# First-layer product tiles padded to 1280 bytes, adjacency ring of four tiles in place of eight

## The chip, the cores and the metric

One core of one Trainium2 chip runs the whole program. The metric is device time in microseconds (us) from one launch; lower is better. Engines are called TensorE (PE in the rows; PEld is its weight load), VectorE (DVE), ScalarE (ACT), GpSimd (POOL) and SyncE (SP, which here only issues DMA loads). SBUF is the on-chip working memory, PSUM the accumulators that TensorE writes.

## The reference, cut to what matters

x is 8192 x 256, adj is 8192 x 8192 with about 0.2% of its entries and the diagonal not zero, weight is 256 x 256.

```python
h = jnp.maximum(_layernorm(x), 0.0)
ba = jnp.maximum(jnp.sign(h), 0.0)
x = x + jax.nn.relu(adj @ (ba @ jnp.sign(weight).T))       # layer 1
h = jnp.maximum(_layernorm(x), 0.0)
head = (adj > 0).astype(adj.dtype)
head = head / jnp.maximum(jnp.sqrt(jnp.sum(head * head, -1, keepdims=True)), 1e-12)
inc = adj + head
x = x + (inc @ h) / jnp.sum(inc, -1, keepdims=True)        # layer 2
```

Both layers multiply the whole adjacency matrix (268 MB) by 256 columns, so it is read from HBM twice.

## The kernel before

**Tiling.** The 8192 output rows are cut into 16 groups (G) of 512 rows, the 8192 summed rows into 64 tiles of 128. A batch is two of these tiles for one group: 128 partitions x 1024 numbers, 512 KB, one DMA. A group has 32 batches (NB), a layer 512.

**Start.** x (transposed) is loaded in 16 pieces, turned into 0 or 1 on VectorE and multiplied by the signs of the weights; ScalarE writes the products into `xw` (`xw_and_ones`), 64 tiles of 256 columns and two columns of ones, from which the row sums of adj come out of the same matmul. This takes about 49 us. The first four adjacency batches are loaded in that time.

**Layer 1** (`group1`, `batch1`, `split1`). SP loads batches into `adj` (`adj_ring`), a ring of SLOTS slots. For each batch ScalarE copies it rounded to fp32r into `hi` (`hi_ring`, four slots, `split_hi`, L300), VectorE subtracts and writes the rest into `lo` (`lo_ring`, four slots, `split_lo`, L501), and TensorE multiplies both parts by two tiles of `xw`: eight matmuls for hi (L778) and eight for lo (L784), with 128 columns of adj as the stationary and the 258 columns of a product tile as the moving operand. The number of nonzeros of each row is counted beside this: a Sign mask on ScalarE in three batches of four (L305), a comparison on VectorE in the fourth (L515, or L523 in a group's first), and a sum of the masks on VectorE (L534). While a group runs, VectorE and ScalarE also do the layer norm of the group before (L554 to L616 and L324 to L334), and ScalarE's queue stores x1 and h_low and loads the next x.

**Layer 2** (`group2`, `make_inc`). VectorE builds inc from adj (L660, L666), ScalarE and GpSimd split it into hi and lo, TensorE multiplies with 512 columns of inc as the moving operand (L832, L838). `h_rest`, the low part of h, lies packed in the memory of `xw`, which layer 1 has finished with.

**What sets the order.** Each engine runs a list written out by hand, and semaphores hold it where data or a buffer is missing. A load of batch k waits for the batch that had the slot before, k - SLOTS: in layer 1 for its lo split and its mask, in layer 2 for its second sum:

```python
for k in range(SLOTS, K1):
    slot_free1(k - SLOTS)
    load_adj(k // NB, k % NB)
...
    sp.wait_ge(inc_ready, JB * (g * NB + b - SLOTS + 1))
    load_adj(g, b)
```

`split_hi` waits for the load (`adj_in`) and for a free slot of `hi` (`parts_free`, which TensorE counts up after a batch).

Of the kernel before, what the change touches and what calls it, by code (L numbers as in the profile page):

```python
# [1 line left out]

# [6 lines left out]
F32R = mybir.dt.float32r  # L23
# [4 lines left out]
P = 128  # L28
TILES = 4
GW = TILES * P  # L30
JB = 2
BATCH = JB * GW
SLOTS = 8
PARTS = 4
MASKS = 4
INCS = 2
# [6 lines left out]
def two_layers(nc, x, x_t, adj_p, w_t, out):  # L43
    N, D = x.shape
    KD = D // P
    J = N // P
    G = N // GW
    NB = J // JB
    K1 = G * NB
    LOADS = NB // SLOTS  # L50
    assert D == 2 * P and G % XTS == 0 and NB == 32 and NB % SLOTS == 0 and TILES * D == BATCH

# [12 lines left out]
    with ExitStack() as ctx:  # L65
        def sb(name, shape, dt=F32):
            return ctx.enter_context(nc.sbuf_tensor(name, shape, dt))

        def sem(name):
            return ctx.enter_context(nc.semaphore(name))  # L70

        hhi = sb("h_high", [P, J, D], F32R)
        xw = sb("xw_and_ones", [P, J, D + 2], F32R)
        adj = sb("adj_ring", [P, SLOTS, BATCH])
        hi = sb("hi_ring", [P, PARTS, BATCH], F32R)
        lo = sb("lo_ring", [P, PARTS, BATCH], F32R)
# [46 lines left out]
        xw_stored = sem("xw_stored")  # L123
        adj_in = [sem(f"adj_in{s}") for s in range(SLOTS)]
        hi_ready = sem("hi_ready")
# [43 lines left out]
        def acc1(q, t, a, b):  # L169
            return ps[:, 4 * q + t, a:b]  # L170
# [48 lines left out]
        def landed(g, b):  # L219
            return 16 * (g * LOADS + b // SLOTS + 1)  # L220

        @block.sync
        def _(sp):
            sp.dma_start(w_raw, wt_v).then_inc(w_in, 16)

            def load_adj(g, b):
                sp.dma_start(adj[:, b % SLOTS, :], adj_p[bass.ds((g * NB + b) * P, P), :]
                             ).then_inc(adj_in[b % SLOTS], 16)
# [503 lines left out]
        def _(pe):  # L732
            mm = nc.tensor.matmul
# [36 lines left out]
            def batch1(g, b, q):  # L770
                k = g * NB + b
                if k == NB - 2:
                    pe.wait_ge(xw_stored, G)
                pe.wait_ge(hi_ready, k + 1)
                for j in range(JB):
                    for t in range(TILES):
                        at = j * GW + t * P
                        mm(acc1(q, t, 0, D + 2), hi[:, b % PARTS, at:at + P], xw[:, JB * b + j, :],  # L778
                           start=b == 0 and j == 0, stop=False, skip_group_check=True)
                pe.wait_ge(lo_ready, k + 1)  # L780
                for j in range(JB):
                    for t in range(TILES):
                        at = j * GW + t * P
                        ins = mm(acc1(q, t, 0, D + 2), lo[:, b % PARTS, at:at + P], xw[:, JB * b + j, :],  # L784
                                 start=False, stop=False, skip_group_check=True)
                ins.then_inc(parts_free, 1)

# [11 lines left out]
            def group1(g, q, chain=True, reuse=True):  # L799
                pe.wait_ge(acc_free, g + 1)  # L800
                if reuse:
                    pe.wait_ge(norm_taken, g - 1)
                for b in range(NB):
                    if g and b == 2:
                        add_counts(g - 1, 1 - q)
                    batch1(g, b, q)
                    if chain and b == 20:
                        turn_norms(g - 1, 1 - q)
# [108 lines left out]
```

## Time and profile before

| | us |
|---|---|
| median of 3 runs (lowest 2452.43, highest 2453.34) | 2453.26 |
| the profiled execution, its own time | 2453.39 |
| its span, first to last instruction | 2451.7 |
| PE busy | 2428.0 (99%) |
| DVE busy | 2248.9 (92%) |
| ACT busy | 1501.8 (61%) |
| POOL busy | 1255.6 (51%) |

Busy time is the union of an engine's instructions, waits not counted. A matmul's duration in the rows is longer than the distance to the next one, since matmuls overlap in the pipeline; the distance is read from the starts. The granted TensorE clock is full in the whole span.

### The profile page before, as it was taken

Reading aid. Unit: us, or ns where it says so; the run is one execution under the profiler, and the core shown is the slowest. Engines: PE = TensorE matmul, PEld = TensorE weight load, DVE = VectorE, ACT = ScalarE, POOL = GpSimd, SP = SyncE. Lnnn points to the kernel's source line nnn. Section 1 sums busy time; section 2 is a strip of 40 time slices with the busy share of each in tenths; the row PEclk is TensorE's granted clock in tenths of the full one; section 3 lists DMA queues with packets and bytes.
Section 4 is the critical chain, followed back from the end, with each engine's and each line's share of the span. In section 5 each row is a group of like instructions: output and inputs, shape, how many; then the busy total and the mean of one; then the engine's idle time right before and its main releaser. Section 6 shows DMA issues by size and latency. Waiting matters only on the chain.

```text
span 2451.7 us, 40040 instructions
## 1 busy us (share of the span) xinstructions
PE 2428.0 (99%) x14704; PEld 2169.1 (88%) x14704; DVE 2248.9 (92%) x3648; ACT 1501.8 (61%) x1572; POOL 1255.6 (51%) x540
## 2 busy tenths in 40 slices
PE   7999999999999999999999999999999999999999
PEld 4999999999999999978888888888888888888887
DVE  5999999999999999999999999999999999999996
ACT  5899999999999999844334344334433434433443
POOL 3000000000000000089888898888888888888887
PEclk9999999999999999999999999999999999999999
DMA  7889888888988888987666666666666666656662
GB/s 265 297 294 301 300 300 300 298 300 298 300 299 300 297 299 298 328 295 231 203 202 212 196 214 208 197 218 204 210 206 202 212 196 210 211 197 218 199 206 94
DMA packets 204245, 601.66 MB, mean 245 GB/s; under 512 B 18384, under 2 KB 66832, under 8 KB 204048
## 3 DMA queue, kind: packets, MB, share of 16 engines
q1 hardware_dynamic: 152080, 545.59, 67.1%
q10 hardware_dynamic: 51968, 53.52, 6.7%
q8 instruction: 115, 1.88, 0.3%
q14 instruction: 82, 0.67, 0.1%
HBM read 574.36 MB, written 24.67 MB: 244 GB/s over the span
## 4 chain that ended last, share of the span: by engine, by line
PE 96%; ACT 1%; DVE 1%; DMA 1%; issue 1%; POOL 0%; ACTq 0%; DVEq 0%; SPq 0%; POOLq 0%
PE ps L832 38%; PE ps L778 19%; PE ps L784 19%; PE ps L838 19%; ACT hi_ring L300 1%; PE ps L873 1%; DMA x_group<-x_t 0%; PE ps L738 0%; ACT inc_ring L305 0%; DMA inc_ring<-x_t 0%; PE ps L746 0%; DVE h_group L493 0%; POOL h_lo L283 0%; DVE ps L660 0%; DVE inc_ring L666 0%
## 5 line engine op out<-in xcount | busy, mean ns | idle before, releaser
L289 POOL TENSOR_TENSOR lo_ring<-inc_ring,hi_ring 128x1024 fp32r<-128x1024 f32 x512 | 1233.6, 2411 | 1162.5 <-ACT hi_ring L421 1156.6
L421 ACT ACTIVATE hi_ring<-inc_ring 128x1024 fp32r<-128x1024 f32 x512 | 543.6, 1062 | 838.3 <-PE ps L838 640.3
L832 PE MATMUL ps<-hi_ring,h_high 128*128 128x512 f32 x2044 | 796.8, 390 | 2.1 <-ACT hi_ring L421 2.1
L832 PE MATMUL ps<-hi_ring,xw_and_ones 128*128 128x512 f32 x2044 | 795.4, 389 | 0.0
L666 DVE TENSOR_TENSOR inc_ring<-adj_ring,ps 128x512 f32<-128x512 f32 x1024 | 658.2, 685 | 83.0 <-POOL lo_ring L289 81.2
L501 DVE TENSOR_TENSOR lo_ring<-adj_ring,hi_ring 128x1024 fp32r<-128x1024 f32 x512 | 626.2, 1226 | 55.4 <-ACT hi_ring L300 53.8
L660 DVE SCALAR_TENSOR_TENSOR ps<-adj_ring,ps 128x512 f32<-128x512 f32 x1024 | 659.5, 690 | 0.4 <-DVE ps L559 0.2
L300 ACT ACTIVATE hi_ring<-adj_ring 128x1024 fp32r<-128x1024 f32 x512 | 537.4, 1053 | 69.0 <-PE ps L784 60.9
L778 PE MATMUL ps<-xw_and_ones,hi_ring 128*128 128x258 f32 x4096 | 577.3, 283 | 0.0
L784 PE MATMUL ps<-xw_and_ones,lo_ring 128*128 128x258 f32 x4096 | 573.0, 282 | 0.0
L838 PE MATMUL ps<-lo_ring,h_high 128*128 128x512 f32 x2044 | 547.0, 389 | 0.7 <-POOL lo_ring L289 0.6
L778 PEld LDWEIGHTS ps<-xw_and_ones,hi_ring 128*128 128x128 f32 x4096 | 526.5, 189 | 0.0
L784 PEld LDWEIGHTS ps<-xw_and_ones,lo_ring 128*128 128x128 f32 x4096 | 525.4, 189 | 0.0
L832 PEld LDWEIGHTS ps<-hi_ring,h_high 128*128 128x128 f32 x2044 | 383.7, 188 | 81.8 <-issue 2.6
L838 PEld LDWEIGHTS ps<-lo_ring,h_high 128*128 128x128 f32 x2044 | 383.3, 188 | 81.8 <-POOL lo_ring L289 2.4
L832 PEld LDWEIGHTS ps<-hi_ring,xw_and_ones 128*128 128x128 f32 x2044 | 383.7, 188 | 79.2
L305 ACT ACTIVATE inc_ring<-adj_ring 128x1024 uint8<-128x1024 f32 x384 | 399.3, 1040 | 0.0
L534 DVE TENSOR_TENSOR inc_ring<-inc_ring 128x512 uint16<-128x512 uint16 x496 | 209.6, 423 | 2.1 <-ACT inc_ring L305 2.0
L515 DVE TENSOR_SCALAR inc_ring<-adj_ring 128x1024 uint8<-128x1024 f32 x112 | 77.2, 690 | 0.2 <-issue 0.2
L694 DVE SCALAR_TENSOR_TENSOR x_group<-ps,inv_degree,x_group 128x256 f32<-128x256 f32 x64 | 26.6, 478 | 33.1 <-PE ps L873 20.6
L329 ACT ACTIVATE h_group<-x_group,ln_shift,inv_root 128x256 f32<-128x256 f32 x60 | 35.2, 587 | 0.0
L310 ACT ACTIVATE xw_and_ones<-ps 128x1024 fp32r<-128x1024 f32 x16 | 16.4, 1025 | 26.2 <-PE ps L746 26.2
(81 smaller groups left out, 329.2 us busy)
## 6 DMA issues: line engine op xcount, KB each, us to landing
adj_ring<-adj_packed SPq DMA_DIRECT2D x1024, 512.0 KB, 4.4
x_group<-x ACTq DMA_DIRECT2D x16, 512.0 KB, 8.7
x_scratch<-x_group ACTq DMA_DIRECT2D x16, 512.0 KB, 6.6
x_group<-x_scratch ACTq DMA_DIRECT2D x16, 512.0 KB, 5.1
hlo_scratch<-h_lo ACTq DMA_DIRECT2D x15, 512.0 KB, 4.8
out<-x_group ACTq DMA_DIRECT2D x15, 512.0 KB, 5.4
xw_and_ones<-hlo_scratch ACTq DMA_DIRECT2D x7, 1024.0 KB, 10.0
inc_ring<-x_t SPq DMA_DIRECT2D x8, 512.0 KB, 5.2
```

The costliest lines, as they stand in the source:

```text
L289: nc.gpsimd.tensor_tensor(lo[:, s, :], inc[:, s % INCS, :], hi[:, s, :].bitcast(F32), ALU.subtract).then_inc(lo_ready, 1)
L300: nc.scalar.activation(hi[:, b % PARTS, :], adj[:, b % SLOTS, :], ACT.Copy).then_inc(hi_ready, 1)
L305: nc.scalar.activation(masks[:, b % MASKS, :], adj[:, b % SLOTS, :], ACT.Sign).then_inc(act_masked, 1)
L421: nc.scalar.activation(hi[:, b % PARTS, :], inc[:, b % INCS, :], ACT.Copy).then_inc(hi_ready, 1)
L501: nc.vector.tensor_tensor(lo[:, b % PARTS, :], adj[:, b % SLOTS, :], hi[:, b % PARTS, :].bitcast(F32), ALU.subtract).then_inc(lo_ready, 1)
L534: nc.vector.tensor_tensor(total, total, masks[:, b % MASKS, :].bitcast(U16), ALU.add).then_inc(counted, 1)
L660: nc.vector.scalar_tensor_tensor(out=u_ps(k, j), in0=adj[:, b % SLOTS, tiles[j]], scalar=0.0, in1=norm_ps(q), op0=ALU.is_gt, op1=ALU.mult) ...
L666: nc.vector.tensor_tensor(inc[:, b % INCS, tiles[j]], adj[:, b % SLOTS, tiles[j]], u_ps(k, j), ALU.add).then_inc(inc_ready, 1)
L778: mm(acc1(q, t, 0, D + 2), hi[:, b % PARTS, at:at + P], xw[:, JB * b + j, :], start=b == 0 and j == 0, stop=False, skip_group_check=True)
L784: ins = mm(acc1(q, t, 0, D + 2), lo[:, b % PARTS, at:at + P], xw[:, JB * b + j, :], start=False, stop=False, skip_group_check=True)
L832: mm(acc2_t(q, f), part[:, JB * b + j, at:at + P], hi[:, b % PARTS, j * GW:(j + 1) * GW], start=b == 0 and j == 0 and part is hhi, stop=Fa ...
L838: ins = mm(acc2_t(q, f), hhi[:, JB * b + j, f * P:(f + 1) * P], lo[:, b % PARTS, j * GW:(j + 1) * GW], start=False, stop=False, skip_group ...
```

## The change

Each of the 64 product tiles takes 320 numbers (1280 bytes) of a partition in place of 258 (1032 bytes); the matmuls read the same 258. The 16 KB per partition that this takes comes from the adjacency ring, which keeps four slots of 4 KB.

```diff
-SLOTS = 8
+SLOTS = 4
+XW_ROW = 320
...
-        xw = sb("xw_and_ones", [P, J, D + 2], F32R)
+        xw = sb("xw_and_ones", [P, J, XW_ROW], F32R)
...
-                        mm(acc1(q, t, 0, D + 2), hi[:, b % PARTS, at:at + P], xw[:, JB * b + j, :],
+                        mm(acc1(q, t, 0, D + 2), hi[:, b % PARTS, at:at + P], xw[:, JB * b + j, 0:D + 2],
...
-                        ins = mm(acc1(q, t, 0, D + 2), lo[:, b % PARTS, at:at + P], xw[:, JB * b + j, :],
+                        ins = mm(acc1(q, t, 0, D + 2), lo[:, b % PARTS, at:at + P], xw[:, JB * b + j, 0:D + 2],
```

The list of instructions of every engine stays as it is. What changes is what a load waits for. These are SP's first adjacency loads before, at the end of the start stage (L227 is `load_adj`, L231 the load of a piece of x; a semaphore in brackets is waited for ahead of the load):

```order
L227 DMA adj_ring<-adj_packed 128x1024
L231 DMA inc_ring<-x_t 128x2x512 [waits binary_ready] x2
L227 DMA adj_ring<-adj_packed 128x1024
L231 DMA x_group<-x_t 128x2x512 [waits binary_ready] x2
L227 DMA adj_ring<-adj_packed 128x1024 x5
L227 DMA adj_ring<-adj_packed 128x1024 [waits counted,lo_ready]
L227 DMA adj_ring<-adj_packed 128x1024 [waits act_masked,lo_ready] x3
L227 DMA adj_ring<-adj_packed 128x1024 [waits lo_ready]
```

And the same place after, where these lines have the numbers L215 and L219:

```order
L215 DMA adj_ring<-adj_packed 128x1024
L219 DMA inc_ring<-x_t 128x2x512 [waits binary_ready] x2
L215 DMA adj_ring<-adj_packed 128x1024
L219 DMA x_group<-x_t 128x2x512 [waits binary_ready] x2
L215 DMA adj_ring<-adj_packed 128x1024
L215 DMA adj_ring<-adj_packed 128x1024 [waits counted,lo_ready]
L215 DMA adj_ring<-adj_packed 128x1024 [waits act_masked,lo_ready] x3
L215 DMA adj_ring<-adj_packed 128x1024 [waits lo_ready]
```

The load that waits for the first count and the first lo split is batch 8's before and batch 4's after; from there on every load waits for the batch four back in place of eight back, in both layers.

## Rows read from the trace of the kernel before

**Rows 1.** Two stretches: us, busy PE, PEld, DVE, ACT, POOL, clock, DMA share, GB/s.

```profile
60.00:1030.00 970.00, 970.00 (x8137) 969.31 (x8136) 914.38 (x1478) 900.97 (x989) 0.00 (x0) 1.00 0.89 300
1100.00:2400.00 1300.00, 1300.00 (x5797) 1077.62 (x5796) 1199.90 (x1959) 524.21 (x504) 1143.30 (x475) 1.00 0.64 207
```

**Rows 2.** Timeline of PE: start, us, engine, line; layer 1.

```profile
49.30 1.19 PE L778 MATMUL ps<-xw_and_ones,hi_ring 128*128 128x258 f32 x8
...
449.74 1.13 PE L778 MATMUL ps<-xw_and_ones,hi_ring 128*128 128x258 f32 x8
450.71 1.11 PE L784 MATMUL ps<-xw_and_ones,lo_ring 128*128 128x258 f32 x8
...
457.37 0.88 PE L778 MATMUL ps<-xw_and_ones,hi_ring 128*128 128x258 f32 x6
...
1034.25 1.11 PE L784 MATMUL ps<-xw_and_ones,lo_ring 128*128 128x258 f32 x8
```

**Rows 3.** Waits of ACT, DVE, SP, 100 to 1000 us: total, times, longest.

```profile
ACT hi_ring L300 <- PE ps L784: 56.6, 73, 0.9
...
DVE lo_ring L501 <- ACT hi_ring L300: 43.4, 72, 1.3
...
SPq L227 <- DVE lo_ring L501: 510.2, 453, 3.0
```

**Rows 4.** Timeline of ACT, DVE, SP around one batch, and DVE's first count.

```profile
444.27 1.05 ACT L300 ACTIVATE hi_ring<-adj_ring 128x1024 fp32r<-128x1024 f32 x1
...
452.39 1.05 ACT L300 ACTIVATE hi_ring<-adj_ring 128x1024 fp32r<-128x1024 f32 x1
...
446.59 1.22 DVE L501 TENSOR_TENSOR lo_ring<-adj_ring,hi_ring 128x1024 fp32r<-128x1024 f32 x1
...
447.84 2.35 SPq L227 DMA_DIRECT2D adj_ring<-adj_packed  x2
...
49.49 0.69 DVE L523 TENSOR_SCALAR inc_ring<-adj_ring 128x1024 uint8<-128x1024 f32 x1
```

**Rows 5.** Loads in 412:438, 438:474, 474:500, 500:535 (median to landing); two busy rows.

```profile
adj_ring<-adj_packed SPq DMA_DIRECT2D x15, 512.0 KB, 5.3
...
adj_ring<-adj_packed SPq DMA_DIRECT2D x18, 512.0 KB, 4.7
...
adj_ring<-adj_packed SPq DMA_DIRECT2D x15, 512.0 KB, 6.5
...
adj_ring<-adj_packed SPq DMA_DIRECT2D x17, 512.0 KB, 4.4
...
412.00:438.00 26.00, 26.00 (x222) 25.95 (x221) 26.00 (x43) 23.34 (x24) 0.00 (x0) 1.00 0.90 316
438.00:474.00 36.00, 36.00 (x303) 36.00 (x302) 32.80 (x56) 34.28 (x40) 0.00 (x0) 1.00 0.88 285
```

**Rows 6.** Matmuls of layer 1, mean ns: all; tile 0's; ns min/median/max.

```profile
L778 PE MATMUL ps<-xw_and_ones,hi_ring 128*128 128x258 f32 x4096 | 577.3, 283 | 0.0
L784 PE MATMUL ps<-xw_and_ones,lo_ring 128*128 128x258 f32 x4096 | 573.0, 282 | 0.0
...
L778 PE MATMUL ps<-xw_and_ones,hi_ring 128*128 128x258 f32 x4 | 0.7, 285 | 0.0
...
L784 PE MATMUL ps<-xw_and_ones,lo_ring 128*128 128x258 f32 x4 | 0.6, 282 | 0.0
...
L784 PE MATMUL ps<-xw_and_ones,lo_ring x3739: 277/282/291, 100.1 to 999.9; 128*128 128x258 f32 x197
```

**Rows 7.** Timeline of PE in layer 2.

```profile
1500.38 1.07 PE L838 MATMUL ps<-lo_ring,h_high 128*128 128x512 f32 x4
...
1503.10 1.07 PE L838 MATMUL ps<-lo_ring,h_high 128*128 128x512 f32 x4
1504.01 0.39 PE L832 MATMUL ps<-hi_ring,h_high 128*128 128x512 f32 x1
```

**Rows 8.** Loads in layer 2, 1100 to 2400 us: count, size, median us to landing.

```profile
adj_ring<-adj_packed SPq DMA_DIRECT2D x475, 512.0 KB, 4.2
```

## The prediction

> **What bounds the kernel now.** I read the busy time by stretches first, to see which engine has no idle time in which layer. In layer 1 (60 to 1030 us) TensorE is busy all of its 970.00 us, VectorE 914.38 and ScalarE 900.97: 94% and 93%. In layer 2 TensorE is full as well, and VectorE stands at 92% [rows 1]. So TensorE sets the pace in both layers, and in the first two other engines are close behind it.
>
> Then the timeline of TensorE. Layer 1 begins at 49.30 us, and its last eight of 8192 matmuls begin at 1034.25 and end their issue at about 1035.2 [rows 2]. That is 986 us for 512 batches: 1.926 us a batch, 7.70 us for four, 61.6 us for a group of 32, and 120.4 ns from one matmul to the next.
>
> Then the list of waits. ScalarE's hi copies do not wait for data there. VectorE's lo splits wait for ScalarE in only 72 of 468 cases, 43.4 us in all. The loads are what waits: SP holds 453 of them, for 510.2 us in all, until a lo split has freed the slot [rows 3]. So today the eight slots are refilled early and the data lies ready long before it is used.
>
> How close a four-slot ring comes is read from one batch. Batch 16 of the seventh group: its hi copy begins at 444.27, its lo split at 446.59 and takes 1.22; 0.03 us after that, at 447.84, SP issues the load that was waiting for this slot [rows 4]. TensorE reads that hi at 449.74 and that lo at 450.71 [rows 2]: the rings of parts run 4.4 and 2.9 us ahead.
>
> **The change, part by part.** It adds and removes no instruction. It moves where the 64 product tiles lie, and it makes every adjacency load wait for the batch four back instead of eight back.
>
> *The wait of the loads.* With four slots the load issued at 447.84 is the one for batch 20. ScalarE ran that batch's hi copy at 452.39, 4.55 us later [rows 4], and TensorE needs it at 457.37 [rows 2]. A load takes 4.4 to 4.7 us from issue to landing in the quieter stretches and 5.3 to 6.5 us in those behind the group's end, where x, x1 and h_low move as well [rows 5]. So the load is no longer hidden by the ring, only by the lead of the parts rings.
>
> What matters is the turn of one slot: load, hi copy, lo split, load again. It may take 7.70 us (four batches). The hi copy takes 1.05 and the lo split 1.22 [rows 4]; for the three handoffs I put 0.2 (one of them is the 0.03 above, the others an estimate of the same order). Between hi copy and lo split there is VectorE's queue: batch 16 waited 446.59 - 445.32 = 1.27 us; the cases in which VectorE itself waits for ScalarE pay 0 [rows 3, 4]. With less lead ScalarE gets ahead less, so I take 0.4 for this.
> - First 26 us of a group: TensorE is fed by a VectorE without any idle time (26.00 of 26.00 us) [rows 5]. Load 5.3 to 6.5; at most four can stand in the queue now, so I take 5.6, nearer the low end. 5.6 + 1.05 + 1.22 + 0.2 + 0.4 = 8.47: 0.77 over, and 26/7.70 = 3.4 turns lose 2.6 us.
> - Other 35.6 us: load 4.4 to 4.7, taken as 4.55. 4.55 + 2.87 = 7.42: 0.28 under, and 4.6 turns give back 1.3 us at most.
>
> Net 1.3 us a group that the lead cannot hold. The chain between the layers runs in 15 of 16 groups; I add 0.3 us a group for work of ScalarE and VectorE that now stands behind a late load in order (the Sign mask and chain steps behind the hi copy; count, statistics and h_low behind the lo split), an estimate of a tenth of the 3.2 us that VectorE idles in the quiet stretch (36.00 - 32.80) [rows 5]. 1.6 x 15 = **+24 us**. Ends: nothing, if load and VectorE's wait both take the low value (5.3 + 2.47 = 7.77 and 4.4 + 2.47 = 6.87, which balances); and with loads of 6.5 and 4.7 and a wait of 1.27 throughout, 2.54 us over in 3.4 turns and 0.74 over in 4.6: 12.0 x 15 = +180 us. Queued behind a waiting load are only later loads, which need later batches.
>
> *The start.* Slot 0 is freed when the first count is done, at 49.49 + 0.69 = 50.18 [rows 4]. A load from there lands by about 54.9, its hi copy is done by 56.1, and TensorE comes to batch 4 at 49.30 + 4 x 1.926 = 57.0. Nothing.
>
> *Layer 2.* There a slot is free when the second sum of its batch is written, and VectorE comes back three batches later. A batch takes 1503.10 - 1500.38 = 2.72 us [rows 7], so 8.2 us stand against a load of 4.2 [rows 8]. Nothing; the landing time would have to double.
>
> *The phase.* A padded row is 1280 bytes = 5 x 256; an unpadded one is 1032 = 4 x 256 + 8, so today tile n begins 8n bytes into 256, and tile 0 alone (and 32) begins as all will after. In layer 1 a matmul's recorded duration has a mean of 283 (hi) and 282 ns (lo), and runs from 277 to 291 for the same 258 columns [rows 6]. Tile 0's four matmuls of one half-batch average 285, of the other 282 [rows 6]; 30.87 us on, tile 32 prints the same two rows. So the nearest rows say +1 ns on the mean, 8192 x 1.0 = +8 us of TensorE time. Bounds: all matmuls at the quickest, 282.5 - 277 = 5.5 ns, -45 us; all at the slowest, +8.5 ns, +70 us. In layer 2, where all operands begin alike, four matmuls of 512 columns take 1504.01 - 1503.10 = 0.91 us [rows 7], 227.5 ns each for 213.3 of streaming at the 2.4 GHz that the full granted clock means [rows 1]: equal phase does not remove the 13 ns on top. Layer 1 has the same: 120.4 - 107.5 = 12.9. I take +8 us on TensorE; but a group that the loads stretch by 1.6 us hides 0.5 of that, 8/16, completely, so it adds 0.
>
> [...]
>
> Sum: 2453.4 (the profiled execution, 0.1 us above the median of the three runs; its span is 2451.7) + 24 + 0 + 0 + 0 = **2477 us**.
>
> **The rivals.**
> 1. *Faster: the equal phase settles at the quick end.* If all matmuls ran like the quickest (277), a group would need 512 x 5.5 ns = 2.8 us less, 58.8, and VectorE's 94.3% of 61.6 = 58.1 lets it. The ring must turn in 7.35 us, which only the low ends allow (6.87 in the quiet part). Half of the gain left: 16 x 1.4 = 22 us, 2431 us. For it: matmuls differ by 14 ns, and something about the addresses must cause it. Against: tile 0. It decides once the mean in layer 1 falls below about 281 ns and no wait for loads appears.
> The Trainium skill, "SBUF — State Buffer", section "Specifications (TRN2)", says that the memory is read in 16-byte lines and that every new line costs. Every odd tile begins 8 bytes into one today, so by the page this rival gains weight; tile 0, which is aligned, is not quicker in the trace.
> 2. *No change: the lead of 2.9 to 4.4 us swallows the bursts* and both turns balance as in the low ends, with the phase at the mean: 2453 us. For it: TensorE never waits now and VectorE idles 3.2 us in the quiet 36. Against: the first 26 us of a group have no idle time.
> 3. *Much slower: loads of 6.5 us and VectorE's full queue* through the first part, 2.54 x 3.4 = 8.6 us, against 1.3 given back: 7.3 x 15 = 110, 2563 us. Against: the long landings come when several loads are issued closely, which four slots prevent.
> 4. *Only the phase counts, as tile 0*: 2453.4 + 8 = 2461 us.
>
> **How the numbers follow.** Chances: forecast 0.50, rival 1 0.17, rival 2 0.13, rival 3 0.10, rival 4 0.10. Predicted is the forecast's 2477. The range leaves out half of rival 1's lower side and most of rival 3: 2436 to 2530; the forecast's own range is 2462 to 2510. About 0.2% (5 us) is what a measurement tells from no change. Faster 0.17 (rival 1), same 0.13 (rival 2), slower 0.70 (forecast, rivals 3 and 4).
>
> **What the profile of after would show.** Waits of ScalarE's hi copies for the adjacency DMA, none today; TensorE waiting for hi or lo in the first half of groups, its busy share in layer 1 about 97%; layer 1 some 1010 us long; SP's waits no longer ahead of need; layer 2 to the microsecond as now. The matmuls' mean duration in layer 1 tells the phase: 283 to 284 by tile 0. The prediction fails if that mean moves by more than 2 ns, or if landings drop well under 5 us once only four loads are open.

## The result, and the profile after

The changed kernel takes 2535.01 us (median of 4 runs, 2531.25 to 2536.53) against 2452.91 for the kernel before (4 runs on the same chip): ratio 1.0332, interval 1.0315 to 1.035. It is slower by 82 us, where the prediction had +24 and a range that ended at 2530.

In the changed kernel every line of these stages has the number of before less 12: hi copy L288, Sign mask L293, lo split L489, layer-1 matmuls L766 and L772, load L215, layer-2 matmuls L820 and L826.

First the two stretches, which answer to [rows 1] (the second begins later, since layer 1 ends later); columns as there.

```profile
60.00:1030.00 970.00, 944.05 (x7574) 917.73 (x7573) 857.09 (x1375) 841.46 (x919) 0.00 (x0) 1.00 0.85 277
1200.00:2400.00 1200.00, 1200.00 (x5352) 994.69 (x5351) 1106.08 (x1806) 483.66 (x465) 1052.29 (x438) 1.00 0.64 207
```

In layer 1 TensorE is no longer full (944 of 970), and 7574 matmuls run where 8137 did, 7% fewer; ScalarE and VectorE have fallen with it (841 and 857), so no engine is full. The busy share, 97%, tells less than the count: a matmul's row lasts 283 ns and the next one starts after 120, so a short stall hides inside it. In layer 2 TensorE still is, and the clock is full in both. The timeline of PE, against [rows 2] and [rows 7]:

```profile
47.80 1.21 PE L766 MATMUL ps<-xw_and_ones,hi_ring 128*128 128x258 f32 x8
...
1109.44 1.22 PE L772 MATMUL ps<-xw_and_ones,lo_ring 128*128 128x258 f32 x8
...
1578.22 1.07 PE L826 MATMUL ps<-lo_ring,h_high 128*128 128x512 f32 x4
...
1580.94 1.07 PE L826 MATMUL ps<-lo_ring,h_high 128*128 128x512 f32 x4
```

Layer 1 lasts from 47.80 to about 1110.7: 1062.9 us against 986.1, +76.8. A batch of layer 2 takes 1580.94 - 1578.22 = 2.72 us as before. Nearly the whole difference of the two profiled executions (2531.25 - 2453.39 = 77.9) lies in layer 1. From the starts of its 8192 matmuls, where a gap is what lies between two starts: gaps over 140 ns add up to 75.9 us beyond 120 ns each (before 4.8), and the other gaps average 120.48 ns (before 119.76): 71.1 + 8192 x 0.72 ns = 77.0.

The list of waits, 100 to 1000 us, columns as in [rows 3]:

```profile
ACT hi_ring L288 <- DMA adj_ring<-adj_packed: 114.2, 124, 4.0
DVE lo_ring L489 <- ACT hi_ring L288: 96.5, 146, 2.3
PEld ps L772 <- DVE lo_ring L489: 32.2, 90, 1.1
PEld ps L766 <- ACT hi_ring L288: 15.1, 18, 1.6
```

ScalarE, which never waited for a load, now does so 124 times; VectorE waits behind it, and TensorE behind VectorE. The chain that ended last, 60 to 1030 us, by line, tells it in one row. After:

```profile
by line: DMA adj_ring<-adj_packed 29.6%; issue 22.6%; ACT hi_ring L288 13.3%; DVE lo_ring L489 11.1%; ACT inc_ring L293 8.1%; DVE inc_ring L522 4.8%; PE ps L772 2.0%; ACT h_group L317 1.7%; PE ps L766 1.7%; DVE inc_ring L503 1.0%; ACT h_hig
```

And before:

```profile
by line: PE ps L778 48.5%; PE ps L784 48.2%; ACT hi_ring L300 1.4%; ACT inc_ring L305 0.7%; issue 0.4%; ACT h_group L329 0.2%; PE ps L790 0.2%; PE ps L795 0.1%; ACT h_high L334 0.1%; ACTq L361 0.1%; ACTq L399 0.0%; ACTq L337 0.0%; ACTq L345
```

Before, the chain is TensorE from end to end. After, it goes round the ring: load, hi copy, lo split, next load ("issue", 22.6%, is time in which the view shows nothing that was waited for). And it holds the Sign mask (L293, 8.1%), for which the prediction's turn had no term; the count (L522, 4.8%) stands in what it called VectorE's queue.

One turn shows why. The load of batch 19 of the seventh group is the first of these SP rows; its landing time (last column) is that of the narrow stretch 475.0 to 475.1 alone:

```profile
475.06 0.33 SPq L215 DMA_DIRECT2D adj_ring<-adj_packed  x1
...
adj_ring<-adj_packed SPq DMA_DIRECT2D x1, 512.0 KB, 4.7
```

So it landed at about 479.8. The timeline of ACT at that time, in a row without idle time:

```profile
479.19 1.04 ACT L288 ACTIVATE hi_ring<-adj_ring 128x1024 fp32r<-128x1024 f32 x1
480.14 1.04 ACT L293 ACTIVATE inc_ring<-adj_ring 128x1024 uint8<-128x1024 f32 x1
481.09 0.59 ACT L317 ACTIVATE h_group<-x_group,ln_shift,inv_root 128x256 f32<-128x256 f32 x1
481.58 1.04 ACT L288 ACTIVATE hi_ring<-adj_ring 128x1024 fp32r<-128x1024 f32 x1
```

The landed batch lies 1.8 us until ScalarE has done the hi copy and the mask of the batch before and a step of the layer norm; its own hi copy is the last row. VectorE is then already waiting (0.80 us) for it:

```profile
482.73 1.23 DVE L489 TENSOR_TENSOR lo_ring<-adj_ring,hi_ring 128x1024 fp32r<-128x1024 f32 x1 [0.80 <-ACT hi_ring L288]
```

The lo split ends at 483.96 and the slot's next load goes out at 483.98: a turn of 8.92 us where 7.70 was to be held. Over all turns of groups 3 to 16, from the start, landing and end of each event in the trace, mean us (first part: the last 4 and first 10 batches of a group, the rest: its other 18):

| | load | landed to hi | hi | hi to lo | lo | lo to load | turn |
|---|---|---|---|---|---|---|---|
| predicted, first part | 5.6 | 0 | 1.05 | 0.4 | 1.22 | 0.2 | 8.47 |
| measured, first part | 5.26 | 0.45 | 1.05 | 0.62 | 1.22 | 0.10 | 8.71 |
| predicted, rest | 4.55 | 0 | 1.05 | 0.4 | 1.22 | 0.2 | 7.42 |
| measured, rest | 4.59 | 0.68 | 1.05 | 0.47 | 1.22 | 0.03 | 8.04 |
| measured, all | 4.88 | 0.58 | 1.05 | 0.53 | 1.22 | 0.06 | 8.33 |

Four slots at 8.33 us a turn give a batch every 2.08 us, 66.6 us for a group of 32; the groups behind the second take 64.5 to 69.9 us (before 61.63). That the sum meets the pace proves little, since in a ring that is always in use it must; which of its terms are to blame is for the experiments. What a landed batch waits for can be read at once: of the 444 landings 145 found ScalarE idle and waited 0.05 us, 187 found it in a Sign mask (0.65 us), 95 in the hi copy of an older batch (1.19 us) and 17 in a step of the layer norm. The lead is gone: TensorE takes a batch's lo 0.46 us after it is written on average (before 3.19).

### The profile page after: what moved, and what is told of

It is laid out like the page before. It is cut to its first block, busy times and chain, and to the rows that moved or that the text cites. A ratio compares the mean times of both kernels' runs of the same rounds, so it can differ in the third digit from the quotient of the medians.

```text
span 2529.5 us, 40040 instructions
## 1 busy us (share of the span) xinstructions
PE 2475.6 (98%) x14704; PEld 2188.0 (86%) x14704; DVE 2256.7 (89%) x3648; ACT 1507.4 (60%) x1572; POOL 1256.1 (50%) x540
## 4 chain that ended last, share of the span: by engine, by line
PE 57%; DMA 13%; ACT 10%; issue 10%; DVE 9%; POOL 0%; ACTq 0%; DVEq 0%; SPq 0%; POOLq 0%
PE ps L820 36%; PE ps L826 18%; DMA adj_ring<-adj_packed 13%; ACT hi_ring L288 5%; DVE lo_ring L489 5%; ACT inc_ring L293 3%; DVE inc_ring L522 2%; PE ps L772 1%; ACT h_group L317 1%; PE ps L766 1%; DMA inc_ring<-x_t 1%; PE ps L861 1%; DVE inc_ring L503 0%; ACT h_high L322 0%; PE ps L726 0%
## 5 line engine op out<-in xcount | busy, mean ns | idle before, releaser
L820 PE MATMUL ps<-hi_ring,h_high 128*128 128x512 f32 x2044 | 797.7, 390 | 3.8 <-ACT hi_ring L409 3.8
L820 PE MATMUL ps<-hi_ring,xw_and_ones 128*128 128x512 f32 x2044 | 796.1, 389 | 0.0
L489 DVE TENSOR_TENSOR lo_ring<-adj_ring,hi_ring 128x1024 fp32r<-128x1024 f32 x512 | 626.0, 1223 | 125.3 <-ACT hi_ring L288 123.1
L288 ACT ACTIVATE hi_ring<-adj_ring 128x1024 fp32r<-128x1024 f32 x512 | 536.3, 1051 | 143.9 <-DMA adj_ring<-adj_packed 136.3
L772 PE MATMUL ps<-xw_and_ones,lo_ring 128*128 128x258 f32 x4096 | 592.3, 287 | 16.0 <-DVE lo_ring L489 10.8
L766 PE MATMUL ps<-xw_and_ones,hi_ring 128*128 128x258 f32 x4096 | 582.9, 285 | 14.3 <-ACT hi_ring L288 14.2
L772 PEld LDWEIGHTS ps<-xw_and_ones,lo_ring 128*128 128x128 f32 x4096 | 528.1, 191 | 39.9 <-DVE lo_ring L489 36.9
L826 PE MATMUL ps<-lo_ring,h_high 128*128 128x512 f32 x2044 | 546.7, 389 | 0.3 <-POOL lo_ring L277 0.3
L766 PEld LDWEIGHTS ps<-xw_and_ones,hi_ring 128*128 128x128 f32 x4096 | 529.0, 191 | 19.6 <-ACT hi_ring L288 18.8
L820 PEld LDWEIGHTS ps<-hi_ring,h_high 128*128 128x128 f32 x2044 | 384.2, 188 | 83.4 <-issue 4.0
L826 PEld LDWEIGHTS ps<-lo_ring,h_high 128*128 128x128 f32 x2044 | 383.4, 188 | 80.8 <-POOL lo_ring L277 1.0
L820 PEld LDWEIGHTS ps<-hi_ring,xw_and_ones 128*128 128x128 f32 x2044 | 384.3, 188 | 79.3
L293 ACT ACTIVATE inc_ring<-adj_ring 128x1024 uint8<-128x1024 f32 x384 | 399.6, 1041 | 0.0
L522 DVE TENSOR_TENSOR inc_ring<-inc_ring 128x512 uint16<-128x512 uint16 x496 | 208.7, 421 | 2.1 <-ACT inc_ring L293 2.0
L726 PE MATMUL ps<-h_lo,averaging 128*128 128x512 f32 x32 | 19.4, 692 | 12.6 <-POOL h_lo L271 12.6
```

The source lines that it names most:

```text
L288: nc.scalar.activation(hi[:, b % PARTS, :], adj[:, b % SLOTS, :], ACT.Copy).then_inc(hi_ready, 1)
L293: nc.scalar.activation(masks[:, b % MASKS, :], adj[:, b % SLOTS, :], ACT.Sign).then_inc(act_masked, 1)
L489: nc.vector.tensor_tensor(lo[:, b % PARTS, :], adj[:, b % SLOTS, :], hi[:, b % PARTS, :].bitcast(F32), ALU.subtract).then_inc(lo_ready, 1)
L522: nc.vector.tensor_tensor(total, total, masks[:, b % MASKS, :].bitcast(U16), ALU.add).then_inc(counted, 1)
L820: mm(acc2_t(q, f), part[:, JB * b + j, at:at + P], hi[:, b % PARTS, j * GW:(j + 1) * GW], start=b == 0 and j == 0 and part is hhi, stop=Fa ...
L826: ins = mm(acc2_t(q, f), hhi[:, JB * b + j, f * P:(f + 1) * P], lo[:, b % PARTS, j * GW:(j + 1) * GW], start=False, stop=False, skip_group ...
```

## The experiments

Theory: the loss is the turn of a four-slot ring, and the turn is longer than predicted because a landed batch queues behind ScalarE's older work. Rivals: the padding itself slows the matmuls; the load time alone is at fault; a ring of any smaller size costs, because the lead shrinks.

**The ring alone.**

```diff
-SLOTS = 8
+SLOTS = 4
```

> Four slots, product tiles unpadded at 1032 bytes. Theory (the ring: a slot's turn of 8.33 us, worked out from the changed kernel's trace as landing 4.89 + wait of the landed batch for ScalarE 0.58 + hi copy to end of lo split 2.81 + 0.05, is longer than four batches, 7.70): about 2529 us, that is all of the +82 us but some 6; mean matmul duration in layer 1 back at 282.3 ns, waits of TensorE in layer 1 about 70 us. Rival (the padded addresses cause the loss, the ring hides its loads): 2453 to 2460 us.

2537.26 us, ratio 1.0342 (1.0315 to 1.0368): the whole loss without any padding, and 8 us above the theory's 2529, which had expected some 6 us back from the matmuls. They are as quick as before (119.81 ns apart), but the gaps over 140 ns grow from 75.9 to 80.9 us. Its waits, 100 to 1000 us, are those of the changed kernel:

```profile
ACT hi_ring L288 <- DMA adj_ring<-adj_packed: 113.2, 107, 4.1
DVE lo_ring L489 <- ACT hi_ring L288: 98.4, 153, 2.4
```

**Five slots, and later six**, rows of 1032 bytes; a batch's slot is its number in the whole program modulo SLOTS.

```diff
-SLOTS = 8
+SLOTS = 5
...
-nc.scalar.activation(hi[:, b % PARTS, :], adj[:, b % SLOTS, :], ACT.Copy)
+nc.scalar.activation(hi[:, b % PARTS, :], adj[:, (g * NB + b) % SLOTS, :], ACT.Copy)
```

> Five slots, product tiles unpadded. Theory of the turn: five batches are 9.63 us against a turn of 8.33, so TensorE is the bound again and only bursts are left: 2453 to 2462 us, waits of TensorE in layer 1 under 10 us. Rival (the loads are limited by DMA throughput or by how many are open, and each slot taken away costs its share): three of the four lost slots still missing, 2500 to 2515 us.

2464.49 us, 1.0044 (1.0029 to 1.0059), 2.5 us above what the theory allowed and 35 below the rival. One more slot brings back 71 of 82 us. ScalarE's waits for loads are halved:

```profile
ACT hi_ring L288 <- DMA adj_ring<-adj_packed: 56.8, 55, 4.2
```

The turn is 9.70 where five slots at full pace allow 5 x 1.926 = 9.63: 10.15 in the first part of a group and 9.35 in the rest. The theory had taken the turn of four slots, 8.33.

> Six slots, rows of 1032 bytes as before. Theory (the turn): five slots lost 11 us with a turn of 9.7 against 9.63; six slots allow 11.55 us a turn, 1.85 more than the turn of five took, so nothing measurable is lost: 2452 to 2456 us. Rival (any smaller ring costs, because the lead shrinks whatever the turn): 2457 to 2460 us.

2454.09 us, 1.0002 (0.9993 to 1.0011), the theory's side. TensorE is full again in 60 to 1030 us, with as many matmuls as in [rows 1]:

```profile
60.00:1030.00 970.00, 970.00 (x8137) 969.30 (x8136) 914.27 (x1478) 901.39 (x989) 0.00 (x0) 1.00 0.89 300
```

So two of the eight slots carry nothing; a smaller ring costs only from the point at which its turn no longer fits.

**ScalarE's queue shortened.** On the changed kernel the Sign masks treat 64 of 1024 columns.

```diff
-nc.scalar.activation(masks[:, b % MASKS, :], adj[:, b % SLOTS, :], ACT.Sign
+nc.scalar.activation(masks[:, b % MASKS, 0:64], adj[:, b % SLOTS, 0:64], ACT.Sign
```

> The changed kernel (four slots, rows of 1280 bytes) with ScalarE's Sign masks cut from 1024 to 64 columns, so 15/16 of these masks are left out and the counts with them; loads, hi copies, lo splits and matmuls stay. Theory (the turn of a slot sets layer 1, and the missed part of it is that a landed batch waits 0.58 us for ScalarE, which stands in the mask of the batch before): that wait falls to about 0.1 and the turn from 8.33 to some 7.7 us, which is four batches: 2460 to 2490 us. Rival (the landing of the loads alone sets the pace; a mask shorter by 1 us lies beside it): 2520 to 2540 us.

2491.01 us, 1.015 (1.0131 to 1.0168), just outside the theory's upper end and far from the rival's 2520. With the same four slots 44 of the 82 us are gone, though a load takes no less time (mean 5.00 against 4.88) and VectorE's queue is no shorter (0.61 against 0.53). The mask row of ACT, 100 to 1000 us, and the wait that is left:

```profile
L293 ACT ACTIVATE inc_ring<-adj_ring 128x64 uint8<-128x64 f32 x339 | 81.0, 239 | 0.0
```

```profile
ACT hi_ring L288 <- DMA adj_ring<-adj_packed: 307.3, 301, 5.0
```

A mask takes 239 ns in place of 1041, and a landed batch waits 0.07 us in place of 0.58. ScalarE now stands idle until the load lands, 301 times, which is the better state: the load is taken up at once. The turn is 8.60 in the first part and 7.58 in the rest, which is now under 7.70; stalls fall from 3.29 to 1.90 us a group in the first part, and from 1.79 to 0.45 in the rest.

**The load shortened.** On the changed kernel, all layer-1 loads behind the first four move 512 of 1024 columns.

```diff
-sp.dma_start(adj[:, b % SLOTS, :], adj_p[bass.ds((g * NB + b) * P, P), :]
+sp.dma_start(adj[:, b % SLOTS, 0:n], adj_p[bass.ds((g * NB + b) * P, P), 0:n]
...
-load_adj(k // NB, k % NB)
+load_adj(k // NB, k % NB, GW)
```

> The changed kernel with every load of layer 1 after the first four moving 512 of its 1024 columns (half of the data of layer 1 is left out; instructions and waits stay). Theory of the turn: landing falls from 4.9 to about 3.7 us, the turn to about 7.1, under four batches: 2453 to 2470 us. Rival (the work of ScalarE and VectorE on four slots is what is too long, whatever the load takes): 2510 to 2535 us.

2463.43 us, 1.0036 (1.0022 to 1.0051), in the theory's range, though its terms came otherwise: a load lands in 3.06 us on average, not 3.7, and the turn is 7.76, not 7.1, as the waits in it grew. Loads, 100 to 1000 us (median to landing):

```profile
adj_ring<-adj_packed SPq DMA_DIRECT2D x464, 256.0 KB, 2.9
```

So either link helps: 1.8 us off the load recover nearly all, 0.5 us off ScalarE's wait about half. With time to spare the waits in the turn stretch (here 1.22 us for ScalarE, 1.16 for VectorE), so they say what is needed only where the turn is over its limit.

**The phase alone.** Eight slots, rows of 1040 bytes, so that tiles begin at multiples of 16 bytes.

```diff
-XW_ROW = 258
+XW_ROW = 260
```

> Eight slots, product tiles of 1040 bytes: every tile begins on a 16-byte boundary, at 16 places of 256. Theory (what a start address does to a matmul averages out unless all are alike, and no boundary of 16 bytes matters): mean matmul duration within 1 ns of 282.3, time within 8 us of 2453. Rival (half of the tiles lose time because they begin 8 bytes into a line of 16, as the Trainium skill's page SBUF - State Buffer, section Specifications, would have it): mean duration 2 to 5 ns lower, 2415 to 2437 us.

2456.11 us, 1.0007 (0.9997 to 1.0016): no change, and matmuls that were not held up last 282.6 ns against 282.3. Then two scans on the changed kernel, each a single execution: the 16 blocks of four tiles begin 16c bytes into 256 in the first, 16c + 8 in the second.

```diff
+def shifted(c):
+    return 4 * c
...
+def moving(tile):
+    at = shifted(tile // TILES)
+    return xw[:, tile, at:at + D + 2]
...
-mm(acc1(q, t, 0, D + 2), hi[:, b % PARTS, at:at + P], xw[:, JB * b + j, 0:D + 2],
+mm(acc1(q, t, 0, D + 2), hi[:, b % PARTS, at:at + P], moving(JB * b + j),
```

> The changed kernel (four slots, rows of 1280 bytes) with the four product tiles of each block c of 16 shifted by 16 c bytes, so that runs of 32 matmuls share one start in 256 bytes, from 0 to 240. Its time is not what is asked: the mean matmul duration by block is. Theory: a tile's start settles it, block 0 at 283 ns as in the changed kernel, the others between 277 and 288. Rival: equal starts alone settle it, whatever they are, and all blocks stand at 283 within 1 ns. Time 2515 to 2545 us.

> As phase_scan, with 8 bytes added to each block's shift: starts 8, 24, ..., 248 in 256. Expected from phase_scan, where the blocks settled at durations between 278.5 (start 16) and 284.6 ns (start 128): again settled values by block, between 277 and 286, at least one of them under 280. Rival (only starts on 16 bytes settle): spread within a block as in the kernel before, 277 to 291, mean 282.3 +- 1. Time 2515 to 2545 us.

2536.99 and 2531.45 us, both held by the ring, but the matmuls' durations can be read. In a block of equal starts they settle, to a value or a short pattern that the start sets. Start 16 (388.4 to 390.4 us), then start 128 (682.2 to 684.2); ns least/median/most:

```profile
L775 PE MATMUL ps<-xw_and_ones,hi_ring x9: 277/279/280, 388.4 to 390.3; 128*128 128x258 f32 x9
...
L775 PE MATMUL ps<-xw_and_ones,hi_ring x9: 282/285/285, 682.2 to 684.2; 128*128 128x258 f32 x9
```

In the first scan the settled mean is 282.9 ns at start 0, 278.5 at 16, 284.6 at 128, and 281.4 to 284.0 elsewhere; in the second 280.3 to 284.0, none under 280, where at least one was expected. Where in a block the mean begins moves these by up to 0.5 ns. The distance from one matmul's start to the next says the same: about 117 ns at start 16, 120 at 0 and 122 at 128.

**A version that uses it.** All tiles at start 16, rows of 1280 bytes, five adjacency slots; to make room the lo ring has three slots.

```diff
-XW_ROW = 258
+XW_ROW = 320
-SLOTS = 8
+SLOTS = 5
+LOS = 3
...
-    return 4 * c
+    return 4 + 0 * c
```

> All product tiles at start 16 in 256 (rows of 1280 bytes, tile moved by 16 bytes), five adjacency slots; the memory for the fifth comes from the lo ring, three slots in place of four, with the waits this needs. Theory: the matmuls settle at a mean duration of 278.5 ns as block 1 of phase_scan did, 3.8 under before, 31 us of TensorE time in layer 1; five slots cost some 11 as in ring5_only: 2425 to 2440 us. Rival (with TensorE at 1.87 us a batch VectorE and the five-slot turn become the bound and give it all back): 2450 to 2470 us.

2467.12 us, 1.0053 (1.0038 to 1.0068): the rival's side. The matmuls did get quicker, 117.10 ns apart where before had 119.76, 8192 x 2.66 ns = 22 us where the theory had 31. But stalls (again what gaps over 140 ns hold beyond 120) are 37 us, where it had some 11. Waits, 100 to 1000 us:

```profile
ACT hi_ring L300 <- DMA adj_ring<-adj_packed: 62.2, 55, 3.5
DVE lo_ring L503 <- issue: 47.7, 66, 2.0
```

A quicker TensorE asks for a turn of 5 x 1.874 = 9.37 us, and the ring has 9.73. The second row is new, so the short lo ring was tried by itself, at the pace of before:

```diff
 SLOTS = 5
+LOS = 3
```

> Five slots and rows of 1032 bytes as in the run that lost 11 us, but a lo ring of three slots, as the kernel with all tiles at start 16 had it. That kernel lost 37 us to waits that its quicker matmuls should have left. Theory (five slots take 9.7 us a turn, quicker matmuls allow only 9.37): at the pace of before the third lo slot matters little, 2462 to 2470 us. Rival (the lo ring of three was the limit: VectorE's lo splits wait for TensorE to free a slot, and the adjacency slot is freed that much later): 2475 to 2495 us.

2468.49 us, 1.0066 (1.0052 to 1.008), the theory's side. The same new wait is there:

```profile
DVE lo_ring L494 <- issue: 39.3, 58, 1.8
```

Yet stalls are 17.6 us against 11.5 with four lo slots and 37.2 with the quicker matmuls: the short lo ring goes with about 6 us. Of these 5.1 lie in the first group, where the load of batch 5 lands late and TensorE stands 1.6 us for it; behind the first group it makes hardly a difference (12.4 us against 11.4), whatever the new row adds up to. The rest of the 37.2 is put down to the pace that the ring cannot follow, as it came with the quicker matmuls.

**Two quick starts in turn.** Rows of 1152 bytes leave room for six slots and a full lo ring; tiles then begin in turn at 16 and 144, or at 24 and 152.

```diff
-XW_ROW = 258
+XW_ROW = 288
-SLOTS = 8
+SLOTS = 6
...
-    return 4 * c
+    return 4 + 0 * c
```

For 24 and 152 the last line is `return 6 + 0 * c`.

> Rows of 1152 bytes and six slots: the tiles begin in turn 16 and 144 bytes into 256. Theory (the turn of a slot limits below six slots, and a matmul's duration is set by the start of its own operand): the settled durations of the scan were 278.5 at 16 and 282.8 at 144, mean 280.65 against 282.5 before, so 1.85 ns x 8192 = 15 us less on TensorE; six slots give a turn 6 x 1.89 = 11.3 us against some 9.8 needed, so stalls stay within 5 us over those of before. 2438 to 2445 us. Rival (a duration settles only after many equal starts, and with alternating starts the mean goes back to 282 to 283): 2450 to 2458 us.

> The same with starts 24 and 152, where the scan showed 281.0 and 280.25: mean 280.6. Theory: 2438 to 2445 us, as for 16 and 144. Rival (only starts that stay equal settle): 2450 to 2458 us.

2456.77 us, 1.0014 (1.0005 to 1.0023), and 2452.44, 0.9995 (0.9986 to 1.0004): the rival both times. ScalarE's waits for loads stay small (3.2 and 7.1 us), but the mean durations are 282.2 and 281.9 ns, near the 282.3 of before. In these two runs a start did not bring its settled duration where the tile before had another start. No version that was tried beats the kernel before.

## Why the prediction was wrong, point by point

**The mechanism was right.** TensorE set the pace, the four-slot ring takes over, ScalarE's hi copies wait for the load. The start and layer 2 stayed as forecast (layer 1 begins at 47.80 against 49.30 us; a batch of layer 2 takes 2.72, its loads 4.2, as in [rows 8]):

```profile
adj_ring<-adj_packed SPq DMA_DIRECT2D x475, 512.0 KB, 4.2
```

**The term that failed is "Other 35.6 us", and with it the net.** The turn there was put at 7.42, 0.28 under the limit, giving back 1.3 us a group. It is 8.04, 0.34 over, and costs 1.79. The load was right (4.59 for 4.55) and VectorE's queue nearly (0.47 for 0.4), the handoff from lo split to load cost 0.03 (the 0.2 stood for three; the other two lie inside the waits). What was left out is the wait of a landed batch for ScalarE: 0.68 us. The prediction let the hi copy begin when the load lands, as though ScalarE were free, although [rows 5] have ScalarE busy for 34.28 of the 36.00 us of that stretch. Shortening the masks took nearly all of this term out (0.10 is left) and put the turn at 7.58 there, near the forecast's 7.42. The upper bound varied the load and VectorE's queue and had this term at zero as well.

**"First 26 us" was nearly right**: 8.47 forecast, 8.71 measured, 2.6 us a group forecast, 3.29 measured. That it came so near is partly luck, as errors cancel: the load is 0.34 shorter than taken, ScalarE's wait adds 0.45 and VectorE's queue 0.22.

**The net.** 3.29 + 1.79 = 5.08 us in each of 14 groups, 0.75 in the first and 4.03 in the second: 75.9, of which 4.8 were there before; 1.6 x 15 = 24 was forecast. The 0.3 us for work "in order" named the right kind of thing at the wrong place: it counted work that stands behind a late load, while what cost was a load that stands behind work. The prediction's own two signs of being wrong could not show this: the matmuls' mean moved by 0.8 ns, not 2, and loads averaged 4.88 us, hardly under 5. TensorE's busy share came to the forecast 97% at more than three times the forecast loss.

**The phase was right, and hidden.** Matmuls that were not held up average 283.1 ns against 282.3 before; tile 0 had said +1. That tile 0 told it is partly luck: in the later runs a start showed its settled duration in runs of 32 equal starts and not where it changed every four matmuls, as it does for tile 0 before. (Layer 2's excess over streaming is 227.5 - 213.3 = 14.2 ns by the prediction's own figures, not 13; nothing hangs on it.) The ring alone takes as long as ring and padding together: without the padding the stalls are 5.0 us longer, so the +6 us that it makes are covered by waits. The row of L772 in 100 to 1000 us, against [rows 6] (the most is now a matmul that was held up):

```profile
L772 PE MATMUL ps<-xw_and_ones,lo_ring x3471: 276/283/388, 99.8 to 999.9; 128*128 128x258 f32 x193
```

**The rivals.** Rival 1's quick end does not come with start 0, which settles at 283. Its support, the rule on 16-byte lines in the Trainium skill, "SBUF — State Buffer", section "Specifications (TRN2)", lends it less than the prediction and the rival of the rows of 1040 bytes took from it: 1032 bytes touch 65 such lines from a start at 0 as from a start at 8, so by it no tile pays more than another (an estimate from the rule's 16 bytes). The runs agree in this: rows of 1040 bytes, which all begin at multiples of 16, changed nothing (1.0007). Rival 2's lead was used up within two groups. Rival 3 was nearer in time (2563) but not in kind: loads averaged 5.26, not 6.5, and VectorE's queue 0.62, not 1.27. Rival 4 is ruled out, since the ring alone makes the whole loss (1.0342) and the padding adds nothing measurable to it. The Trainium skill, "TensorE: Matmul & The Clock Gate", section "Back-to-back issue gap", gives N/2.4 + 2.5 ns as the gap of a single matmul in isolation (110.0 ns for 258 columns, an estimate from it) and says that in a stream of weight loads and matmuls both set the distance. In these streams the distance was 117.1 to 120.5 ns at equal columns and equal weight loads, by the start of the operand.

## What to carry to other kernels

A ring of slots holds the pace only if the whole turn fits into slots x pace, and the turn has a term at every engine that takes the batch up: a load that lands finds an engine that was 93% to 95% busy before the change mostly in the middle of older work, and that wait (here 0.5 to 0.7 us of 8.3) must be in the sum, in the quiet stretches too. Spare in one stretch pays for another only where that term leaves any. Rings are cheap to size by trial: six slots did what eight do, five lost 11 us and four lost 82.

## What the runs showed of the hardware that was not expected

- The pace of equal matmuls depends on where the moving operand begins within 256 bytes, and on what began before it: settled means of 278.5 ns (start 16) to 284.6 (start 128) for 258 columns, 117.10 ns from one to the next with all at 16. With starts 16 and 144 in turn the mean was 282.2 again.
- This pace repeats exactly: before, 14 of the 15 distances from one group's start to the next are 61.63 us.
- Half the bytes (256 KB in place of 512) landed in 3.06 us on average in place of 4.88, so a load's time fell by less than its size.
